# Delta rule in a two-layer decoder kernel: a right-looking block solve, whole-tile relayouts, and both compactions ahead of the high levels

**Trace summary.** The page is one execution under the profiler, slowest core; times in us unless marked ns, Lnnn a source line. Parts: engine busy times, 40 slices in busy tenths (PEclk is TensorE's granted clock), DMA queues, the critical chain, the costliest instruction groups (busy, mean ns, idle before and its releaser), DMA issues. The chain is left out here.

```text
span 482.2 us, 8932 instructions; the slowest of 8 cores (467.1 to 482.2 us)
## 1 busy us (share of the span) xinstructions
PE 320.9 (67%) x3516; PEld 236.4 (49%) x3523; DVE 236.9 (49%) x603; ACT 145.3 (30%) x272; POOL 120.8 (25%) x151
## 2 busy tenths in 40 slices
PE   3785785657666686189835676442588995867993
PEld 3443563434434484055514455442476874744792
DVE  2696432156225422848889996790840223314111
ACT  3121324133344663244541200000023233343232
POOL 1584511024122003802215782301214021000000
PEclk9997887875975769578985778666556558866896
DMA  5420000051000000001000001019020004700000
GB/s 109 84 38 3 1 3 3 1 132 17 1 0 1 0 1 2 0 10 56 1 0 1 2 1 14 14 31 37 2 41 7 1 1 123 228 0 0 1 1 22
DMA packets 37306, 11.94 MB, mean 25 GB/s; under 512 B 25865, under 2 KB 35281, under 8 KB 37266
## 3 DMA queue, kind: packets, MB, share of 16 engines
q1 hardware_dynamic: 32626, 10.86, 10.7%
q10 hardware_dynamic: 4640, 0.53, 2.3%
HBM read 10.31 MB, written 1.06 MB: 24 GB/s over the span
## 5 line engine op out<-in xcount | busy, mean ns | idle before, releaser
L1940 PE MATMUL psum<-dr_kq,dr_kSq 64*64 64x64 f32 (+1 forms) x640 | 29.9, 265 | 25.1 <-DVE dr_kq L2326 22.5
L1940 PEld LDWEIGHTS psum<-dr_kq,dr_kSq 64*64 64x64 f32 (+1 forms) x640 | 28.0, 169 | 27.6 <-issue 27.4
L2094 ACT ACTIVATE dr_Y<-psum 128x256 f32<-128x256 f32 x4 | 1.5, 384 | 61.8 <-PE psum L1841 61.7
L2149 POOL TENSOR_TENSOR dr_kSq<-dr_kSq,dr_decay 128x256 f32<-128x256 f32 x16 | 13.7, 858 | 23.0 <-PE psum L1940 19.6
L130 DVE TENSOR_TENSOR X<-ln_rstd,psum 128x256 f32<-128x256 f32 x12 | 4.5, 417 | 26.8 <-ACT ln_rstd L124 26.8
L878 POOL TENSOR_TENSOR xattn_exp<-xattn_exp,xattn_row_inv 128x512 f32<-128x512 f32 x8 | 8.2, 1044 | 37.3 <-DVE xattn_row_inv L855 37.3
L1437 DVE SCALAR_TENSOR_TENSOR dr_spent<-dr_charge 128x32 f32<-128x32 f32 x63 | 14.1, 224 | 2.1
L1433 DVE SCALAR_TENSOR_TENSOR dr_charge<-dr_spent,dr_charge 128x32 f32<-128x32 f32 x64 | 13.7, 214 | 1.9
L108 PE MATMUL psum<-X,centring 128*128 128x256 f32 x24 | 7.6, 443 | 9.7 <-PEq L68 9.7
L2168 POOL TENSOR_TENSOR dr_G<-dr_log_q,block_mask 128x512 f32<-128x512 f32 x4 | 4.1, 1040 | 39.4 <-DMA dr_log_q<-G_blocks_dram 39.4
L516 POOL TENSOR_TENSOR attn_probs<-attn_exp,attn_row_inv 128x1024 f32<-128x1024 f32 x4 | 7.6, 1901 | 25.2 <-DVE attn_row_inv L473 25.2
(11 more groups left out here) (399 smaller groups left out, 887.8 us busy)
## 6 DMA issues: line engine op xcount, KB each, us to landing
experts_w<-in_L_ffn_w_dram SPq DMA_DIRECT2D x16, 256.0 KB, 5.5
room<-in_L_attn_Wff_dram SPq DMA_DIRECT2D x3, 256.0 KB, 3.5
systems_dram<-dr_compact SPq DMA_DIRECT2D x16, 17.0 KB
dr_system<-systems_dram SPq DMA_DIRECT2D x2, 136.0 KB, 2.5
attn_w_x_rows<-in_x_dram SPq DMA_DIRECT2D x1, 256.0 KB, 3.6
attn_w_rows<-in_L_attn_Wq_dram SPq DMA_DIRECT2D x1, 256.0 KB, 4.3
attn_w_rows<-in_L_attn_Wk_dram SPq DMA_DIRECT2D x1, 256.0 KB, 4.8
attn_w_rows<-in_L_attn_Wv_dram SPq DMA_DIRECT2D x1, 256.0 KB, 5.6
```

What stands on the lines that cost most here:

```text
L1940: last = nc.tensor.matmul(out[into[j], :, n, :], kS[x][r, n, keys], rhs[r, :, 1, :, :], start=True, stop=True)
L2149: pool.tensor_tensor(ks, ks, total.unsqueeze(2).to_broadcast([P, HB * (LR >> l), 1 << l]), ALU.mult).then_inc(kS_scaled[l], 1)
```

**Old kernel.**

- device time, median of 3 runs: 485.48 us (484.86 to 488.86)
- the profiled execution: span from first to last instruction: 482.2 us (its own device time is not among the three runs)
- PE busy: 320.9 us (67%)
- DVE busy: 236.9 us (49%)
- ACT busy: 145.3 us (30%)
- POOL busy: 120.8 us (25%)
- DMA packets: 37306, of them under 512 B 25865
- DVE, 304 to 319 us: 13.90 us busy
- DMA share, 319 to 336 us: 0.95
- granted clock, 336 to 355 us: 0.50
- granted clock, 355 to 375 us: 0.59

**Computes.**

```python
def step(carry, ins):
    s, mem = carry
    qt, kt, vt, dt, at, bt = ins
    ...                                   # mem, spike; alpha and beta from them
    s = s * alpha[..., None]
    pred = jnp.einsum('bhk,bhkv->bhv', kt, s)
    s = s + (beta * kt)[..., None] * (vt - pred)[:, :, None, :]
    out = jnp.einsum('bhk,bhkv->bhv', qt, s)
    return ((s, mem), out)
...
_, y = jax.lax.scan(step, (s0, m0), xs)
```

**Change tried.** Four things. The block solve goes by columns: once column `j` is final, its product with the scaled system is added to all later columns. The order of axes in device memory becomes (head and sequence, block, ...), so that one descriptor spans all 128 partitions; a relayout becomes one transfer, or two of half the partitions, in place of eight. The work of the two queues is shared out anew: systems go half on each, G and GT of the first pair on different ones, with GT sent as soon as the solve is done. And both pairs' LOW levels and compactions come first; the HIGH levels go pair by pair, each with its own pair's solve between.

```diff
-    dram = lambda name, c: [nc.dram_tensor(f"{name}{p}_dram", (NB, 2 * HB, BLOCK, c), ...
+    dram = lambda name, c: [nc.dram_tensor(f"{name}{p}_dram", (2 * HB, NB, BLOCK, c), ...
...
-    def return_blocks(eng, p):
-        eng.wait_ge(q_eps_ready, NT)
-        eng.wait_ge(solved, 2 * p + 2)
-        eng.dma_start(G_dram[p].rearrange("b n i c -> (b n) i c"), G_rows[p][:, :, :]).then_inc(blocks_out[p], 16)
-        eng.dma_start(GT_dram[p].rearrange("b n c i -> (b n) c i"), Gb[p][:, :, :]).then_inc(blocks_out[p], 16)
-        eng.wait_ge(blocks_out[p], 32)
-        for b in range(NB):
-            eng.dma_start(rows(back[p], b), G_dram[p][b, :, :, :].rearrange("n i c -> i n c")).then_inc(blocks_back[p], 16)
-        for b in range(NB):
-            eng.dma_start(rows(back_t[p], (b + NB // 2) % NB), GT_dram[p][b, :, :, :].rearrange("n c i -> c n i")
-                          ).then_inc(turned_back[p], 16)
+    def send_systems(eng, p, half):
+        eng.wait_ge(compacted, 2 * p + 2)
+        by_row = systems_dram[p].rearrange("n b j i -> (b j) n i")
+        eng.dma_start(by_row[half, :, :], compact[p][half, :, :]).then_inc(systems_out, 16)
+        eng.wait_ge(systems_out, 32 * (p + 1))
+        by_system = systems_dram[p].rearrange("n b j i -> (n b) j i")
+        eng.dma_start(system[p][half, :, :], by_system[half, :, :]).then_inc(systems_in, 16)
+
+    def blocks_to_memory(eng, p):
+        eng.wait_ge(solved, p + 1)
+        eng.dma_start(G_dram[p].rearrange("n b i c -> (n b) i c"), G_rows[p][:, :, :]).then_inc(blocks_out[p], 16)
+
+    def turned_to_memory(eng, p):
+        eng.wait_ge(solving, (p + 1) * SOLVE_STEPS)
+        eng.dma_start(GT_dram[p].rearrange("n b c i -> (n b) c i"), Gb[p][:, :, :]).then_inc(turned_out[p], 16)
+
+    def blocks_to_rows(eng, p):
         eng.wait_ge(q_eps_ready, NT)
+        eng.wait_ge(blocks_out[p], 16)
+        eng.dma_start(back[p][:, :, :], G_dram[p].rearrange("n b i c -> (b i) n c")).then_inc(blocks_back[p], 16)
+
+    def turned_to_rows(eng, p):
+        eng.wait_ge(q_eps_ready, NT)
+        eng.wait_ge(turned_out[p], 16)
+        by_row = GT_dram[p].rearrange("n b c i -> (b c) n i")
+        for here, there in ((TOP_HALF, LOW_HALF), (LOW_HALF, TOP_HALF)):
+            eng.dma_start(back_t[p][here, :, :], by_row[there, :, :]).then_inc(turned_back[p], 16)
...                                                     # SyncE's queue
         for p in range(2):
-            sync.wait_ge(compacted, 2 * p + 2)
-            for b in range(NB):
-                sync.dma_start(systems_dram[p][b, :, :, :].rearrange("n j i -> j n i"), rows(compact[p], b)).then_inc(systems_out, 16)
-            sync.wait_ge(systems_out, 16 * NB * (p + 1))
-            sync.dma_start(system[p][:, :, :], systems_dram[p].rearrange("b n j i -> (b n) j i")).then_inc(systems_in, 16)
-        return_blocks(sync, 1)
+            send_systems(sync, p, TOP_HALF)
+        turned_to_memory(sync, 0)
+        turned_to_rows(sync, 0)
+        turned_to_memory(sync, 1)
+        blocks_to_memory(sync, 1)
+        blocks_to_rows(sync, 1)
+        turned_to_rows(sync, 1)
...                                                     # TensorE
-        for l in HIGH:
-            for x in range(NT):
-                level(x, l)
+        for pair in PAIRS:
+            for l in HIGH:
+                for x in pair:
+                    level(x, l)
...                                                     # ScalarE's queue
-        return_blocks(act, 0)
+        for p in range(2):
+            send_systems(act, p, LOW_HALF)
+        blocks_to_memory(act, 0)
+        blocks_to_rows(act, 0)
...                                                     # VectorE
-        def solve_row(p, i):
+        def solve_column(p, j):
...
-            t = product[p][:, 0:i, 0:i]
-            dve.tensor_tensor(t, Gb[p][:, 0:i, 0:i], scaled_system[p][:, 0:i, i].unsqueeze(1).to_broadcast([P, i, i]), ALU.mult
-                              ).then_inc(solving, 1)
-            dve.wait_ge(solving, done + 2 * i)
-            dve.tensor_reduce(Gb[p][:, 0:i, i], t, AX_X, ALU.add).then_inc(solving, 1)
+            cols, below = j + 1, BLOCK - 1 - j
+            t = product[p][:, 0:cols, 0:below]
+            dve.tensor_tensor(t, Gb[p][:, 0:cols, j].unsqueeze(2).to_broadcast([P, cols, below]),
+                              scaled_system[p][:, j:j + 1, j + 1:BLOCK].to_broadcast([P, cols, below]), ALU.mult
+                              ).then_inc(solving, 1)
+            dve.wait_ge(solving, done + 2 * j + 2)
+            dve.tensor_tensor(Gb[p][:, 0:cols, j + 1:BLOCK], Gb[p][:, 0:cols, j + 1:BLOCK], t, ALU.add).then_inc(solving, 1)
...
-        WAIT = 4
         for p, pair in enumerate(PAIRS):
             slot = 0
             for l in LOW:
...
-                    if p == 1 and slot >= WAIT:
-                        solve_part(0, slot - WAIT, 2 * TOP - WAIT)
                     slot += 1
             for x in pair:
                 compact_system(x)
-        slot = 0
-        for l in HIGH:
-            for x in range(NT):
-                if l < LEVELS - 1:
-                    scale(x, l)
-                keep_ct(x, l)
-                keep_pt(x, l)
-                if slot >= WAIT:
-                    solve_part(1, slot - WAIT, 2 * NT - WAIT)
-                slot += 1
+        for p, pair in enumerate(PAIRS):
+            slot = 0
+            for l in HIGH:
+                for x in pair:
+                    if l < LEVELS - 1:
+                        scale(x, l)
+                    keep_ct(x, l)
+                    keep_pt(x, l)
+                    solve_part(p, slot, 2 * len(HIGH))
+                    slot += 1
```

More of the change, by code:

```diff
@@ L1712, in delta_rule @@
     NB = 2 * T // BLOCK
-    dram = lambda name, c: [nc.dram_tensor(f"{name}{p}_dram", (NB, 2 * HB, BLOCK, c), F32, kind="Internal").ap() for p in range(2)]
+    dram = lambda name, c: [nc.dram_tensor(f"{name}{p}_dram", (2 * HB, NB, BLOCK, c), F32, kind="Internal").ap() for p in range(2)]
     systems_dram, G_dram, GT_dram = dram("systems", BLOCK + 1), dram("G_blocks", BLOCK), dram("GT_blocks", BLOCK)
@@ L1731, in delta_rule @@
     systems_out, systems_in = k.delta_sems["systems_out"], k.delta_sems["systems_in"]
-    blocks_out, blocks_back, turned_back = ([k.delta_sems[f"{n}{p}"] for p in range(2)]
-                                            for n in ("blocks_out", "blocks_back", "turned_back"))
+    blocks_out, blocks_back, turned_out, turned_back = (
+        [k.delta_sems[f"{n}{p}"] for p in range(2)] for n in ("blocks_out", "blocks_back", "turned_out", "turned_back"))
+    SOLVE_STEPS = 2 * BLOCK - 1
     block = s.block()
@@ L1799, in each @@
                 step(y)
-    def rows(m, b):
-        return m[b * BLOCK:(b + 1) * BLOCK, :, :]
-    def return_blocks(eng, p):
-        eng.wait_ge(q_eps_ready, NT)
-        eng.wait_ge(solved, 2 * p + 2)
-        eng.dma_start(G_dram[p].rearrange("b n i c -> (b n) i c"), G_rows[p][:, :, :]).then_inc(blocks_out[p], 16)
-        eng.dma_start(GT_dram[p].rearrange("b n c i -> (b n) c i"), Gb[p][:, :, :]).then_inc(blocks_out[p], 16)
-        eng.wait_ge(blocks_out[p], 32)
-        for b in range(NB):
-            eng.dma_start(rows(back[p], b), G_dram[p][b, :, :, :].rearrange("n i c -> i n c")).then_inc(blocks_back[p], 16)
-        for b in range(NB):
-            eng.dma_start(rows(back_t[p], (b + NB // 2) % NB), GT_dram[p][b, :, :, :].rearrange("n c i -> c n i")
-                          ).then_inc(turned_back[p], 16)
+    TOP_HALF, LOW_HALF = slice(0, P // 2), slice(P // 2, P)
+    def send_systems(eng, p, half):
[12 more added lines that the diff above has]
+    def blocks_to_rows(eng, p):
+        eng.wait_ge(q_eps_ready, NT)
+        eng.wait_ge(blocks_out[p], 16)
[6 more added lines that the diff above has]
+            eng.dma_start(back_t[p][here, :, :], by_row[there, :, :]).then_inc(turned_back[p], 16)
     @block.sync
@@ L2166, in expand @@
             shape = [P, HB, T // BLOCK, BLOCK]
-            pool.wait_ge(returned[x // 2], 16 * NB)
+            pool.wait_ge(returned[x // 2], 16 if dst is G else 32)
             pool.tensor_tensor(dst[x][:, :, :].rearrange("p n (b c) -> p n b c", c=BLOCK),
@@ L2363, in compact_system @@
                               CT_low[x][:, :, :].rearrange("p n (b i) -> p n i b", i=BLOCK), AX_X, ALU.add).then_inc(compacted, 1)
-        STEPS = 2 * BLOCK
         def solve_start(p):
-            dve.wait_ge(systems_in, 16 * (p + 1))
+            dve.wait_ge(systems_in, 32 * (p + 1))
             s_of = system[p][:, :, BLOCK]
@@ L2373, in solve_start @@
                             ).then_inc(solving, 1)
-        def solve_row(p, i):
-            done = p * (2 * BLOCK - 1)
-            t = product[p][:, 0:i, 0:i]
-            if i == 1:
+        def solve_column(p, j):
+            done = p * SOLVE_STEPS
+            cols, below = j + 1, BLOCK - 1 - j
+            t = product[p][:, 0:cols, 0:below]
+            if j == 0:
```

(19 more changed lines are left out.)

**Effect.** Run time went down by 4.4%.

| | before | after |
|---|---|---|
| device time, median of 4 runs each | 485.17 us (484.43 to 488.86) | 460.95 us (459.90 to 469.14) |
| ratio, 95% interval | | 0.9556 (0.9497 to 0.9615) |
| profiled execution, device time | | 459.90 us |
| profiled execution, span | 482.2 us | 458.0 us |
| DVE busy | 236.9 us | 233.7 us |

Some executions of every kernel, the old one too, run some per cent longer; the ratios leave them out, while the medians in microseconds keep them. The ratio stands for 485.17 x 0.0444 = 21.5 us less. The engines are busy nearly as long as before, so this is waiting time that has gone.

The account below looks back on a forecast made before the run. The prediction took the chain of compaction, relayouts, VectorE's block solve and products to bound the delta stage. Values read 16 us earlier, 1.5 us ahead of the head means, less 1 us of clock: 485.5 - 16.5 = 469 us, range 462 to 477.

Parts of the forecast that it names:

- the chain of compaction, relayout and solve: Delta stage: bounded by compaction, relayout through device memory, VectorE's block solve, relayout back and triangular products, not by an engine.
- The second compaction's end near 305: VectorE, low levels: without the wait and the interleaved solve columns, the second compaction ends near 305, where it ran 318.57 to 320.48.
- The solves: VectorE: first solve ends about 319, as before, with the second pair's systems travelling beneath; second follows at once, ending near 333.
- The saving per solve: Column steps on VectorE: at most 64 elements, 0.26 us against 0.54 us, summed over fifteen steps some 1.5 us.
- Values are read from about 336 instead of 351.97: 16 us: TensorE's reading of values, after the first pair's blocks return by about 327, two expansions and two rounds of products: 16 us earlier.
- the return: First pair's blocks, solve to use: back by about 327 if one transfer takes no longer than eight, 6.5 us.
- The head means, 1.5 us: Ahead of the head means: the second pair's blocks return near 343, POOL expands early and gives back about 1.5 us.
- The clock, 1 us lost: TensorE, with less idle time behind it, may be granted a lower clock and return 1 us of the gain.
- The other side, 492 us: Single transfers in 64-byte pieces run far slower, some 20 us more per round trip: about 492 us; chance of slower 0.03.

**Why the prediction was right in direction and 5 us short in size.**

**The main cause.** The kernel became 21.5 us faster (ratio 0.956, 0.950 to 0.962) mainly because both compactions now stand ahead of the high levels, so that the second pair's trip through device memory runs beneath the first pair's solve. VectorE waited 5.7 and 10.1 us (medians over cores) for the two pairs' systems and in the same profile of the changed kernel waits for neither. With the new order alone the kernel took 16.8 us less on one chip (0.965, 0.959 to 0.972) and 18.5 us less on another (0.962, 0.946 to 0.977); with the new relayouts alone it took 9.5 us less (0.980, 0.967 to 0.994) and VectorE's wait for the second systems stayed at 9.6 us. The parts do not add up (18.5 and 9.5 us against 22.0 together), though the intervals are wide enough for that to be noise. The profiles show where they meet. Up to the reading of values they nearly add: 13.1 us by the order, 4.5 by the relayouts and 2.7 to 3.5 by the column solve, against 19.3 together. Behind it they do not: each alone shortens the stretch to the first kept output (by 2.3 and 3.1 us), and both together by no more (2.6 us).

**The forecast in numbers.** It was 469 us, 16.5 us less than before, within 462 to 477. By the ratio the changed kernel stands at 463.6 us (485.17 x 0.9556); the plain median of its four runs, 460.95 us, lies just under that range.

**That the chain of compaction, relayout and solve bounds the stage, not an engine.** Right. Busy times hardly moved (VectorE 236.9 to 233.7 us), and most of the waits went.

**The second compaction's end near 305 on the clock of the trace before, 18 us after the first compaction's start.** It came after about 16.0 us (305.15 + 1.91 - 291.04), so 2 us of the gain were missed here. Once the waits and the interleaved columns were gone, the low levels ran at VectorE's own pace: it was busy for 14.00 of the 14.00 us from 293 to 307 us.

**The solves: first to about 319, second to about 333, 32 and 46 us after the first compaction.** They ended after 28.6 and 42.9 us. That both solves follow each other without a wait was right in this profile; with the changed kernel on another chip VectorE waited 0.2 to 1.7 us for the second systems. The 3 us are the early compaction and a somewhat shorter first solve. The saving per solve, predicted as 1.5 us, was 1.2 to 1.5 us: with the row solve put back and all else as changed, the two solves took 2.7 us longer from start to end, and the kernel 464.1 us (ratio 0.966 against 0.956, intervals overlapping). The gain of small steps was partly eaten: a 63-element step took 0.22 us by itself and 1.09 us beside GpSimd's expansion.

**"Values are read from about 336 instead of 351.97: 16 us". This term was too small.** The saving was 19.4 us (medians over cores). On the clock of the trace before, 336 is 49 us after the first compaction; values were read 43.6 us after it. The forecast let the first solve end after 32 us, the first pair's blocks take 8 us from there to their use, and their expansion and TensorE's products 9 us. Measured were 28.6, 6.4 and 8.6 us. So the products took what was forecast; mis-sized were the end of the first solve, by 3.4 us, and the return, by 1.6 us.

The path was also drawn differently from what the runs show. In the forecast TensorE's products end last, 3 us behind the second solve. In the profile the two end together: on the slowest core the last product ended at 333.71 us of the span (330.42 + 3.29), the last solve step at 333.73 (333.54 + 0.19), and TensorE read values at 334.52, after 0.82 us of waiting for VectorE's addition. Each can come out last: with the row solve put back VectorE did, by 1.1 us on six of eight cores; with every transfer cut into eight pieces on the same queues TensorE did, by 1.3 to 3.0 us.

The return was forecast by the 6.5 us that eight transfers for the second pair's G had taken; for the first pair's G they had taken 14.5 us, while the second pair's systems were on their way, and the single transfer took 4.3. Part of this comes from the order: with the new order and the old transfers the first G was expanded 8.9 us after the first solve, against 15.3 before and 6.5 in the changed kernel. Part comes from the single transfer: eight pieces on the same queues delayed the first G by 2.0 us (9.6 against 7.6 us on the same chip) and left the kernel's time where it was (0.947 against 0.946).

**The head means, 1.5 us.** Mis-sized: from the reading of values to the first kept output the stage became 2.6 us shorter (26.1 to 23.5 us). GpSimd's first work for the first pair's head means started 15.5 us after the reading of values, right behind the second pair's last expansion; now it starts after 12.9 us, and GpSimd has idled 3.6 us before it.

**The clock, 1 us lost.** No such loss shows. Granted clock over four stretches of the changed kernel's slowest core; columns are busy time of PE, PEld, DVE, ACT and POOL, granted clock, DMA share, GB/s:

```profile
293.00:307.00 14.00, 10.00 (x256) 9.41 (x256) 14.00 (x27) 0.00 (x0) 5.66 (x8) 0.88 0.16 22
307.00:320.00 13.00, 6.80 (x128) 6.17 (x128) 11.79 (x45) 0.00 (x0) 1.25 (x2) 0.67 0.16 23
320.00:334.00 14.00, 10.48 (x192) 9.92 (x192) 12.97 (x43) 0.77 (x2) 4.03 (x4) 0.50 0.26 40
334.00:360.00 26.00, 25.40 (x524) 23.08 (x524) 6.93 (x14) 11.24 (x20) 6.56 (x6) 0.71 0.14 23
```

In the last stretch, behind the reading of values, the clock was 0.71 (0.50 is the lower of the two levels, 1.2 GHz). Taken over the 26 us from the reading of values on every core, it was 0.72 to 0.75 in the changed kernel; before, it was 0.67 to 0.76 on seven cores and 0.57 on the slowest. On that core the way to the first kept output took 31.6 us, where the others took 24.3 to 26.6. This is no gain to be claimed for the change, as single cores of later runs show the same: with the order alone one core had 0.50 and took 31.4 us.

**The other side, 492 us.** It rested on single transfers of 64-byte pieces being far slower than eight short ones. They were not: for G coming back 4.3 us from issue to use, against 6.5 and 14.5 us by eight transfers.

**What stays open.** The times do not place the shares closer than some us. The old relayouts put back into the changed kernel cost 8 to 10 us in the profile (values read 53.3 us after the first compaction against 43.6 and 45.7 us), but the kernel's time, 467.6 us in the median of four runs, has no usable interval. The old order put back cost 14.4 us up to the reading of values in an execution of 474.5 us, but only about 7 us by the ratio (0.970), which rests on two executions. Which part of the relayouts' gain comes from two queues and which from sending GT apart from G was not tried by itself.

**What to carry to other kernels.**

Before shortening a trip through memory, ask what the waiting engine could do in the meantime: here the reordering alone took 16.8 to 18.5 us off, and an 11 us trip cost VectorE nothing on most cores. When a wait is hidden, recount every chain that meets at the next step; here VectorE's solve and TensorE's products ended within 0.3 us of each other in the first profile, so slowing either one shows. A price read from one transfer holds for its surroundings: the same eight transfers took 6.5 us for one pair and 14.5 us for the other, beside another trip. A trip whose length varies from core to core and chip to chip is better hidden than tuned.

**What the runs showed of the hardware.**

**The trip out varies widely.** Writing the same 136 KB of systems in 68-byte pieces took 6.1 to 11.6 us to the load's issue on the cores of one execution of the changed kernel, 10.1 to 13.3 us on another chip, and up to 14.3 us with the row solve put back. As eight transfers on one queue it took 8.5 to 16.9 us.

**VectorE's small steps stall beside GpSimd.** A 64-element product or sum with both inputs in SBUF took 0.22 us, and up to 0.96 or 1.09 us when GpSimd's 1.02 us expansions ran; four such steps (1.09, 0.41, 0.96 and 0.96 us) added 2.5 us to the second solve on the slowest core of the changed kernel. The Trainium skill's page "SBUF — State Buffer", in "Who interferes with whom", says that a VectorE instruction with two SBUF inputs contends with a GpSimd instruction that reads SBUF. The trace agrees: the longest steps lose nearly one whole GpSimd instruction (1.09 - 0.22 = 0.87 us).

**TensorE stops inside a level in some executions.** With the old relayouts put back, core 1 shows a group of 32 matmuls broken up (23 and 9), and a little later VectorE waiting 2.36 us for a group:

```profile
297.50 1.02 PE L1941 MATMUL psum<-dr_kq,dr_kSq 64*64 64x64 f32 x23 [0.98 <-DVE dr_kq L2328]
298.86 0.50 PE L1941 MATMUL psum<-dr_kq,dr_kSq 64*64 64x64 f32 x9 [0.34 <-issue]
...
302.66 0.69 DVE L2328 TENSOR_TENSOR dr_kq<-dr_kq,dr_decay 128x512 f32<-128x512 f32 x1 [2.36 <-remote]
```

In such executions the way from first to second compaction is longer, up to 19.2 us (core 7 of that kernel) against 14.1 us at best, while systems are on their way. The profile names nothing of the kernel that ended these gaps ("issue", "remote"), and the cause was not tried.

**A single core can be granted less clock for the same work.** With the order alone, core 7 of one execution had a granted clock of 0.50 over the 26 us from the reading of values, with TensorE busy all the time; four matmuls of 128x512 took 3.78 us there and 1.98 to 2.35 us on the other seven cores, and the way to the first kept output 31.4 us against 22.7 to 25.3 us.
